# Self-attention of a decoder layer: weights times values and row sums in four 32-column strips

## The chip, the core and the metric

The kernel runs on one core of a Trainium2 chip. A core has five engines that run their own instruction streams and wait for each other by semaphores: TensorE (PE in the profile; its weight loads are shown as PEld), VectorE (DVE), ScalarE (ACT), GpSimd (POOL) and SyncE (SP), which here only issues DMAs. TensorE multiplies a stationary operand (up to 128 x 128, loaded ahead) with a moving one and writes into PSUM, eight banks of 512 fp32 for each of 128 partitions; the others work from SBUF, and VectorE and ScalarE from PSUM too. The metric is device time in microseconds.

## The reference

One decoder layer in fp32 on `x` of 2 x 512 x 256: windowed self-attention, cross-attention to 2 x 1024 context rows, and a mixture of 32 experts with two shared ones. Only the first part is touched:

```python
q = (x @ Wq.T).reshape(B, T, 16, 16)            # 16 heads of 16
k, v = split(x @ Wkv.T)                         # 4 key/value heads of 16, each serves 4 query heads
q, k = rope(q / (norm(q) + EPS)), rope(k / (norm(k) + EPS))
mask = (cols <= rows) & (cols > rows - 128)
attn = softmax(where(mask, q @ k.T / 4, -inf))
y = (attn @ v).reshape(B, T, 256)
x = x + y @ Wproj.T
```

## The kernel before, in words

Each engine's program is written out by hand, and so is its order; nothing schedules it. The kernel has three stages: self-attention (to about 173 us of the span), cross-attention, experts. The change lies in the first.

Self-attention starts with the normalisation of `x` on VectorE (`stats`, `mv`, `ve`, `sd`, `rstd`, then `xn`, L940 to L956), transposes of `xn` on TensorE (L1341) and the q, k, v projections (L1737 to L1739, a helper that makes three fp32r products of high and low parts). Beside it GpSimd splits the weights `wqkv` and `wp` into high and low parts (L420, L422, L428, L430) and, between the two, clears `va` and sets its columns of ones (L423, L426).

Then comes the attention loop, once for each batch (`Fori(0, B)`), written out over 16 units n: tile t = n // 4 of 128 queries and key/value head g = n % 4, which serves four query heads. A tile needs its own 128 keys and, for t > 0, the 128 keys before. For each unit:

- TensorE: scores of unit n + 1 (`scores`, L1381 to L1386, keys on the partitions of the result, 64 rows deep), transposes of the rotated q and k of the next tile (`turn_heads`, L1371, in the units with g < 3), and weights times values of unit n (`weigh`). With g = 2 the output projection of the tile before (`project_y`) follows.
- ScalarE: exponential of unit n + 1 into `E` (L683), half of the transposed heads (`even_heads`, L673, L675), with g = 1 the values of a later tile placed in `va` (`place_v`, L664) and `yh`, with g = 3 the high parts `hl` of the rotated q and k (`high_heads`, L656, L657), and `copy_out` of unit n.
- VectorE: the window mask on the older half of `E` (`mask_unit`), the other half of the transposed heads, normalisation and cosine of q and k, and for each pair of heads `divide`, `low_y` and the residual.
- GpSimd: the sine part of the rotation and the low parts of `hl` (L453), and pieces of the split of the context.

`va` holds, for each tile, head g and each r of the four query heads, a stationary block of 128 columns: the 16 values at columns 16 r to 16 r + 15 of the first 64, ones at the same place of the second 64, zeros elsewhere. So four products with the four query heads' weights add up in one bank of 128 partitions: rows 0 to 63 are the four heads' results, rows 64 to 127 the row sums, each repeated 16 times. `copy_out` takes both halves to `y` and `rowsum` in SBUF, at the rows of the head pair, and `divide` makes the reciprocal and the product there. The bank is `n % 2`; it is free again when `copy_out` has run (`y_ok`).

An fp32 product in the code, such as those of `weigh`, stands in the trace as two matmuls and two weight loads; the listings of the program show it as one row.

## Time and profile before

| | |
|---|---|
| timed runs, median (lowest to highest of 3) | 1015.89 us (1015.83 to 1017.35) |
| profiled execution, first to last instruction (span) | 1014.7 us |
| TensorE busy, weight loads busy | 928.7 us (92%), 740.5 us (73%) |
| VectorE, ScalarE, GpSimd busy | 688.5, 617.7, 342.5 us |
| attention loop, first batch, first `weigh` to last | 58.9 to 109.4 us: PE busy 46.35 of 50.50, DVE 29.39, ACT 33.19, POOL 17.57 |
| attention loop, second batch | 116.9 to 167.6 us: PE 46.52 of 50.70, DVE 29.40, ACT 33.08, POOL 17.61 |

The profiled execution gives only its span as its own time; the timed runs also hold what lies around it. Busy is the time in which an engine has at least one instruction at work. Durations of matmuls overlap, since a matmul is still on its way through the array when the next one starts: how fast they follow each other is read from the distance of their starts. TensorE's clock is granted at full (2.4 GHz, shown as 1.0) or half (1.2 GHz); the mean over the span is 0.971.

### The profile page before, as it was taken

How to read it: one execution, taken by the hardware profiler on the slowest of the kernel's cores; microseconds unless marked ns; L12 is line 12 of the kernel's file. 1: busy time of each engine (PE TensorE's matmuls, PEld its weight loads, DVE VectorE, ACT ScalarE, POOL GpSimd, SP SyncE). 2: the span in 40 equal slices, each digit the busy share in tenths (PEclk: the TensorE clock that was granted, in tenths of full speed). 3: DMA queues.
4: the chain of work that ended last, by engine and by line, in shares of the span. 5: the costliest groups of instructions: out<-in, count | busy, mean ns of one | idle time of the engine just before them, and what ended most of it. 6: DMA issues, size and time to landing. Idle time of an engine off the chain costs nothing.

```text
span 1014.7 us, 16469 instructions
## 1 busy us (share of the span) xinstructions
PE 928.7 (92%) x4996; PEld 740.5 (73%) x4996; DVE 688.5 (68%) x1022; ACT 617.7 (61%) x1156; POOL 342.5 (34%) x423
## 2 busy tenths in 40 slices
PE   2489897699999999999999999897899999999997
PEld 2357686488787778788787778596677777777775
DVE  6446555788888888888888888555655555555554
ACT  1466655598899898898899898744222222222222
POOL 5133334052232424242232422163244433433440
PEclk9779998799999999999999999899999999999999
DMA  4000000000000000000000000201011111111111
GB/s 146 0 1 1 1 0 0 1 16 17 1 16 0 16 0 16 0 0 16 0 0 0 0 0 1 60 6 32 32 47 47 47 44 35 46 47 47 47 31 42
DMA packets 10778, 21.62 MB, mean 21 GB/s; under 512 B 2465, under 2 KB 5153, under 8 KB 10530
## 3 DMA queue, kind: packets, MB, share of 16 engines
q1 hardware_dynamic: 10754, 21.32, 6.7%
q8 instruction: 13, 0.21, 0.1%
q14 instruction: 11, 0.09, 0.0%
HBM read 20.27 MB, written 1.05 MB: 21 GB/s over the span
## 4 chain that ended last, share of the span: by engine, by line
PE 62%; DVE 15%; issue 12%; ACT 8%; POOL 2%; DVEq 0%; DMA 0%; ACTq 0%; POOLq 0%; SPq 0%
PE banks L1739 8%; PE banks L1737 8%; PE banks L1738 8%; PE banks L1501 6%; DVE nmax L1141 3%; PE banks L1512 3%; DVE pT_l L1147 3%; PE banks L1697 3%; PE banks L1513 3%; PE banks L1699 3%; PE banks L1698 3%; PE banks L1491 3%; PE banks L1394 3%; PE banks L1492 2%; DVE k_st L1136 2%
## 5 line engine op out<-in xcount | busy, mean ns | idle before, releaser
L1147 DVE TENSOR_TENSOR pT_l<-banks,pT_h 128x512 fp32r<-128x512 f32 x256 | 168.0, 687 | 60.3 <-ACT pT_h L762 56.0
L1141 DVE TENSOR_REDUCE nmax<-banks 128x1 f32<-128x1024 f32 x128 | 156.7, 1224 | 9.6 <-PE banks L1492 3.5
L1501 PEld LDWEIGHTS banks<-ident,probs 128*128 128x128 f32 x1024 | 121.3, 140 | 46.5 <-DVE pT_l L1147 22.1
L1501 PE MATMUL banks<-ident,probs 128*128 128x128 f32 x1024 | 149.9, 274 | 5.1 <-DVE pT_l L1147 2.6
L762 ACT ACTIVATE pT_h<-banks 128x512 fp32r<-128x512 f32 x256 | 144.7, 597 | 9.2 <-PE banks L1501 4.9
L756 ACT ACTIVATE probs<-banks,nmax 128x1024 f32<-128x1024 f32 x128 | 142.7, 1115 | 6.3 <-DVE nmax L1141 5.2
L1512 PE MATMUL banks<-pT_h,v_hl 128*128 128x512 f32 x256 | 120.7, 471 | 3.6 <-DVE pT_l L1147 3.3
L1737 PE MATMUL banks<-nT_h,wf_h 128*128 128x512 f32 x272 | 118.8, 437 | 1.6 <-DVE hid L1269 1.6
L885 ACT ACTIVATE hid_h<-hid 128x512 fp32r<-128x512 f32 x68 | 43.0, 632 | 123.6 <-DVE hid L1272 111.9
L532 POOL TENSOR_TENSOR o_all<-o_all,o_low 64x512 f32 (+1 forms) x32 | 41.2, 1286 | 205.9 <-ACT o_low L769 205.9
L1739 PE MATMUL banks<-nT_h,wf_l 128*128 128x512 f32 x272 | 107.5, 395 | 0.0
L1491 PE MATMUL banks<-k_st,q_hh 128*128 128x512 f32 x256 | 103.3, 403 | 4.5 <-DVEq L1129 4.3
L1738 PE MATMUL banks<-nT_l,wf_h 128*128 128x512 f32 x272 | 106.5, 392 | 0.0
L583 POOL CAST wf_h<-wf_raw 128x512 fp32r<-128x512 f32 x64 | 44.5, 695 | 180.3 <-PE banks L1699 119.5
L1492 PE MATMUL banks<-k_st,q_ll 128*128 128x512 f32 x256 | 101.4, 396 | 0.0
L1513 PE MATMUL banks<-pT_l,v_hl 128*128 128x512 f32 x256 | 100.8, 394 | 0.0
L1274 DVE TENSOR_TENSOR hid_l<-hid,hid_h 128x512 fp32r<-128x512 f32 x68 | 67.2, 988 | 47.5 <-ACT hid_h L885 47.5
L881 ACT ACTIVATE sg<-banks 128x512 f32<-128x512 f32 x68 | 40.6, 596 | 88.9 <-PE banks L1739 88.9
L1263 DVE TENSOR_TENSOR gc<-banks,sg 128x512 f32<-128x512 f32 x64 | 44.3, 692 | 68.8 <-ACT sg L881 66.6
L590 POOL TENSOR_TENSOR wf_l<-wf_raw,wf_h 128x512 fp32r<-128x512 f32 x68 | 69.0, 1015 | 11.5 <-POOL wf_h L583 11.5
L1512 PEld LDWEIGHTS banks<-pT_h,v_hl 128*128 128x128 f32 x256 | 48.4, 189 | 17.0 <-DVE pT_l L1147 15.5
L1737 PEld LDWEIGHTS banks<-nT_h,wf_h 128*128 128x128 f32 x272 | 52.0, 191 | 12.0 <-DVE hid L1269 2.5
(237 smaller groups left out, 1976.8 us busy)
## 6 DMA issues: line engine op xcount, KB each, us to landing
wf_raw<-wf_dram SPq DMA_DIRECT2D x34, 384.0 KB, 3.0
wraw<-wx_dram SPq DMA_DIRECT2D x8, 384.0 KB, 3.0
x_sb<-x_dram SPq DMA_DIRECT2D x2, 512.0 KB, 4.0
ctxT<-ctxT_dram SPq DMA_DIRECT2D x1, 1024.0 KB, 7.9
out_dram<-y_out SPq DMA_DIRECT2D x4, 256.0 KB, 2.5
sel<-sel_dram SPq DMA_DIRECT2D x1, 768.0 KB, 6.7
wqkv<-wqkv_dram SPq DMA_DIRECT2D x1, 384.0 KB, 6.0
wp<-wp_dram SPq DMA_DIRECT2D x1, 256.0 KB, 6.5
```

The lines of the kernel that those rows point to most:

```text
L756: act.activation(probs[:, h, q], banks[:, S_BANK + 2 * (q % 2):S_BANK + 2 * (q % 2) + 2] .rearrange("p a n -> p (a n)"), ACT.Exp, bias=nma ...
L762: act.activation(pT_h[:, kb % 4], banks[:, PT_BANK + kb % 2], ACT.Copy).then_inc(pTh_ok, 1)
L1141: dve.tensor_reduce(nmax[:, h * QB + q:h * QB + q + 1], banks[:, S_BANK + 2 * (q % 2):S_BANK + 2 * (q % 2) + 2] .rearrange("p a n -> p (a ...
L1147: dve.tensor_tensor(pT_l[:, kb % 4], banks[:, PT_BANK + kb % 2], pT_h[:, kb % 4].bitcast(F32), ALU.subtract).then_inc(pTl_ok, 1)
L1491: pe.matmul(dst, q_hh[:, b, h, q * P:(q + 1) * P], keys, start=True, stop=False)
L1492: mm = pe.matmul(dst, q_ll[:, b, h, q * P:(q + 1) * P], keys, start=False, stop=True)
L1501: mm = pe.transpose(banks[:, PT_BANK + kb % 2, q * P:(q + 1) * P], probs[:, h, q, kb * P:(kb + 1) * P], ident[:])
L1512: pe.matmul(banks[:, O_BANK], v, pT_h[:, kb % 4], start=(kb == 0), stop=False)
L1513: mm = pe.matmul(banks[:, O_BANK], v, pT_l[:, kb % 4], start=False, stop=(kb == KB - 1))
L1737: pe.matmul(dst, ah, bh, start=(k == 0), stop=False)
L1738: pe.matmul(dst, ah, bl, start=False, stop=False)
L1739: mm = pe.matmul(dst, al, bh, start=False, stop=(k == n - 1))
```

## The change

`weigh` no longer uses one block of 128 stationary columns. The stationary operand is 32 columns wide, and the result of query head r goes to partitions 32 r to 32 r + 31 of the bank: four strips. The values stand in `vz`: 32 columns for each tile and head, the 16 values in the first half for even g and in the second half for odd g, zeros in the other. The ones stand in `onez` in the same two ways. So two heads g, g + 1 add up in one bank (`g // 2`), results in columns 0 to 127 and row sums in columns 128 to 255. Each set of one key tile is now four products with `vz` and four with `onez`. `copy_out` and the semaphore `y_ok` are gone: `divide` takes the reciprocal from the bank and multiplies from the bank, and the bank is free when it has been divided (`yn_ok`). The rows of `wp` are put in the new order of heads ahead of the launch. GpSimd clears `vz` and `onez` instead of `va`.

```diff
-        va = sa("va", [P, TILES, NKV, REP, 2 * GW], F32)
+        vz = sa("vz", [P, TILES, NKV, 2 * HD], F32)
+        onez = sa("onez", [P, 2, 2 * HD], F32)
...
-            pool.memset(va[:], 0.0).then_inc(ones_ok, 1)
-            pool.wait_ge(ones_ok, 1)
-            for r in range(REP):
-                pool.memset(va[:, :, :, r, GW + r * HD:GW + (r + 1) * HD], 1.0).then_inc(ones_ok, 1)
+            pool.memset(vz[:], 0.0).then_inc(ones_ok, 1)
+            pool.memset(onez[:], 0.0).then_inc(ones_ok, 1)
+            pool.wait_ge(ones_ok, 2)
+            for half in range(2):
+                pool.memset(onez[:, half, half * HD:(half + 1) * HD], 1.0).then_inc(ones_ok, 1)
...
-                for r in range(REP):
-                    last = act.activation(va[:, t % TILES, :, r, r * HD:(r + 1) * HD],
-                                          qkv[:, tile, QKC:QKV].rearrange("p o (g d) -> p (o g) d", g=NKV), ACT.Copy)
+                for odd in range(2):
+                    last = act.activation(vz[:, t % TILES, odd:NKV:2, odd * HD:(odd + 1) * HD],
+                                          qkv[:, tile, QKC:QKV].rearrange("p o (g d) -> p (o g) d", g=NKV)[:, odd:NKV:2],
+                                          ACT.Copy)
...
-                act.wait_ge(pv_done, unit + 3)
-                rows = slice(GW * (g % 2), GW * (g % 2) + GW)
-                act.activation(rowsum[rows, t % 2, g // 2], banks[GW:2 * GW, n % 2, 0:P], ACT.Copy)
-                act.activation(y[rows, t % 2, g // 2], banks[0:GW, n % 2, 0:P], ACT.Copy).then_inc(y_ok, 1)
...
-                    dve.wait_ge(y_ok, b * UNITS + t * NKV + 2 * k + 4)
-                    dve.reciprocal(rowsum[:, t % 2, k], rowsum[:, t % 2, k]).then_inc(rec_ok, 1)
+                    dve.wait_ge(pv_done, b * UNITS + t * NKV + 2 * k + 4)
+                    dve.reciprocal(rowsum[:, k], banks[:, k, P:2 * P]).then_inc(rec_ok, 1)
                     dve.wait_ge(rec_ok, count)
-                    dve.tensor_tensor(y[:, t % 2, k], y[:, t % 2, k], rowsum[:, t % 2, k], ALU.mult).then_inc(yn_ok, 1)
+                    dve.tensor_tensor(y[:, t % 2, k], banks[:, k, 0:P], rowsum[:, k], ALU.mult).then_inc(yn_ok, 1)
...
-                pe.wait_ge(y_ok, b * UNITS + n + 1)
-                for r in range(REP):
-                    mm = pe.matmul(banks[:, n % 2, 0:P], va[:, t, g, r], E[:, n % 2, 1, r, :], start=(r == 0),
-                                   stop=(t == 0 and r == REP - 1))
+                if g % 2 == 0:
+                    pe.wait_ge(yn_ok, b * UNITS // 2 + n // 2 + 1)
+
+                def strips(tile, own):
+                    for at, weights in ((0, vz[:, tile, g]), (P, onez[:, g % 2])):
+                        for r in range(REP):
+                            mm = pe.matmul(banks[32 * r:32 * r + 32, g // 2, at:at + P], weights, E[:, n % 2, own, r, :],
+                                           start=(own == 1 and g % 2 == 0 and at == 0),
+                                           stop=(g % 2 == 1 and own == (0 if t else 1)), skip_group_check=True)
+                    return mm
+
+                mm = strips(t, 1)
                 if t:
                     pe.wait_ge(mask_ok, b * (UNITS - NKV) + n - NKV + 1)
-                    for r in range(REP):
-                        mm = pe.matmul(banks[:, n % 2, 0:P], va[:, t - 1, g, r], E[:, n % 2, 0, r, :], start=False,
-                                       stop=(r == REP - 1))
+                    mm = strips(t - 1, 0)
                 mm.then_inc(pv_done, 1)
```

TensorE's program at the first unit of the second tile, before (scores, transposes of the next tile, then the two sets; ISA and REGISTER_ALU rows are semaphore and register work):

```order
L1381 MATMUL banks<-qT,kT 128x512
L1384 MATMUL banks<-qT,kT 128x512
L1386 MATMUL banks<-causal,identb 128x512
L1365 ISA
L1367 REGISTER_ALU
L1371 MATMUL banks<-ident,hl 128x128 x4
L1391 REGISTER_ALU
L1394 MATMUL banks<-E,va 128x128 x4
L1397 ISA
L1399 MATMUL banks<-E,va 128x128 x4
```

and the same place of the changed program:

```order
L1373 MATMUL banks<-qT,kT 128x512
L1376 MATMUL banks<-qT,kT 128x512
L1378 MATMUL banks<-causal,identb 128x512
L1357 ISA
L1359 REGISTER_ALU
L1363 MATMUL banks<-ident,hl 128x128 x4
L1383 REGISTER_ALU
L1385 REGISTER_ALU
L1390 MATMUL banks<-E,vz 32x128 x4
L1390 MATMUL banks<-E,onez 32x128 x4
L1397 ISA
L1390 MATMUL banks<-E,vz 32x128 x4
L1390 MATMUL banks<-E,onez 32x128 x4
```

Nothing else moved on TensorE: each row of four products has become two, and the wait for the bank stands at every second unit. GpSimd's program at the start, before:

```order
L422 TENSOR_TENSOR wqkv_l<-wqkv,wqkv_h 128x768
L423 MEMSET va 128x8192
L426 MEMSET va 128x16x16 x4
L428 CAST wp_h<-wp 128x512
L430 TENSOR_TENSOR wp_l<-wp,wp_h 128x512
```

and of the changed program:

```order
L422 TENSOR_TENSOR wqkv_l<-wqkv,wqkv_h 128x768
L423 MEMSET vz 128x512
L424 MEMSET onez 128x64
L427 MEMSET onez 128x16 x2
L429 CAST wp_h<-wp 128x512
L431 TENSOR_TENSOR wp_l<-wp,wp_h 128x512
```

The order is the same; the cleared tile has 512 columns for 8192.

## Rows read from the trace of the kernel before

**Rows 1.** The page's first line.

```profile
span 1014.7 us, 16469 instructions
```

**Rows 2.** Chain of waits, 0 to 20 us: start us, us, what.

```profile
10.83 6.64 DVE sd L951
```

**Rows 3.** Timeline of GpSimd at the start: start us, us, instruction [idle before].

```profile
8.77 1.80 POOL L422 TENSOR_TENSOR wqkv_l<-wqkv,wqkv_h 128x768 fp32r<-128x768 f32 x1
10.51 6.92 POOL L423 MEMSET va<- 128x8192 f32 x1
...
18.51 0.66 POOL L428 CAST wp_h<-wp 128x512 fp32r<-128x512 f32 x1
19.25 1.27 POOL L430 TENSOR_TENSOR wp_l<-wp,wp_h 128x512 fp32r<-128x512 f32 x1
```

**Rows 4.** Timeline of TensorE, one tile of the loop.

```profile
84.80 1.06 PE L1394 MATMUL banks<-E,va 128*128 128x128 f32 x8
85.69 1.06 PE L1399 MATMUL banks<-E,va 128*128 128x128 f32 x8
86.68 0.50 PE L1381 MATMUL banks<-qT,kT 64*128 64x512 f32 x1
87.02 0.39 PE L1384 MATMUL banks<-qT,kT 64*128 64x512 f32 x1
87.34 0.39 PE L1386 MATMUL banks<-causal,identb 128*128 128x512 bf16 x1
87.57 0.60 PE L1371 MATMUL banks<-ident,hl 128*128 128x128 f32 x4
88.01 1.06 PE L1394 MATMUL banks<-E,va 128*128 128x128 f32 x8
...
98.49 0.63 PE L1371 MATMUL banks<-ident,hl 128*128 128x128 f32 x4 [1.09 <-POOL hl L453]
```

**Rows 5.** TensorE's waits, 58 to 175 us: total us, times, longest.

```profile
PE banks L1371 <- POOL hl L453: 8.3, 6, 2.0
PE banks L1737 <- DVE yl L1040: 5.9, 2, 3.0
```

**Rows 6.** Timeline of ScalarE and GpSimd in a tile's fourth unit.

```profile
95.59 0.62 ACT L656 ACTIVATE hl<-rb 128x512 fp32r<-128x512 f32 x1
...
96.56 1.69 POOL L453 TENSOR_TENSOR hl<-rb,hl 128x512 fp32r<-128x512 f32 x2 [4.97 <-ACT hl L657]
```

**Rows 7.** Timeline of VectorE: `xn` of the first and of the second batch.

```profile
18.10 1.22 DVE L956 TENSOR_SCALAR xn<-x_sb,mv,rstd 128x256 f32 x2 [0.40 <-DVE rstd L952]
...
29.69 0.74 DVE L956 TENSOR_SCALAR xn<-x_sb,mv,rstd 128x256 f32 x2
```

**Rows 8.** Timeline at the end of the first batch.

```profile
110.37 0.27 ACT L692 ACTIVATE rowsum<-banks 64x128 f32<-64x128 f32 x1 [1.96 <-PE banks L1399]
...
110.95 0.95 DVE L1033 RECIPROCAL rowsum<-rowsum 128x128 f32<-128x128 f32 x1 [2.10 <-ACT y L693]
```

**Rows 9.** Lines L1582, L1676: ns min/median/max, first and last start us; then L1676's timeline.

```profile
L1582 PE MATMUL banks<-bo,ones x8: 587/606/1056, 650.1 to 653.6; 1*128 1x512 f32 x8
...
L1676 PE MATMUL banks<-ident,lgT x8: 214/222/223, 705.0 to 705.4; 32*128 32x32 f32 x8
...
704.96 0.65 PE L1676 MATMUL banks<-ident,lgT 32*128 32x32 f32 x8 [0.77 <-ACT lgT L895]
```

**Rows 10.** Timeline of TensorE at the router's logits.

```profile
693.75 0.28 PE L1598 MATMUL banks<-wo_h,on_l 128*128 128x256 f32 x1
693.87 0.40 PE L1618 MATMUL banks<-nT_h,wg_h 128*32 128x512 f32 x1
694.10 0.40 PE L1618 MATMUL banks<-nT_h,wg_l 128*32 128x512 f32 x1
```

**Rows 11.** Second batch, 127.3 to 130.5 us: busy times, PEclk; chain of waits there.

```profile
127.30:130.50 3.20, 3.20 (x17) 3.20 (x16) 2.25 (x4) 0.59 (x1) 1.27 (x3) 0.50 0.00 0
...
127.45 1.71 PE banks L1394 x8
```

More of the change, by code:

```diff
@@ L111, in mk_decoder @@
         kT = sa("kT", [64, TILES, NKV, P], F32R)
-        va = sa("va", [P, TILES, NKV, REP, 2 * GW], F32)
+        vz = sa("vz", [P, TILES, NKV, 2 * HD], F32)
+        onez = sa("onez", [P, 2, 2 * HD], F32)
         E = sa("E", [P, 2, 2, REP, P], F32)
         y = sa("y", [P, 2, KC, P], F32)
-        rowsum = sa("rowsum", [P, 2, KC, P], F32)
+        rowsum = sa("rowsum", [P, KC, P], F32)
         yh = sa("yh", [P, KC, P], F32R)
@@ L326, in mk_decoder @@
         pv_done = sem("pv_done")
-        y_ok = sem("y_ok")
         yh_ok = sem("yh_ok")
@@ L373, in _ @@
             sp.sem_inc(pv_done, 2)
-            sp.sem_inc(y_ok, 2)
+            sp.sem_inc(yn_ok, 2)
             sp.dma_start(ctxT[:], ins["ctxT"]).then_inc(ctx_in, 16)
@@ L618, in copy_yh @@
             def copy_yh(b, t):
-                act.wait_ge(yn_ok, (b * TILES + t + 1) * KC)
+                act.wait_ge(yn_ok, (b * TILES + t + 1) * KC + 2)
                 if t:
@@ L684, in exp_unit @@
                                ACT.Exp, scale=SCALE_A).then_inc(exp_ok, 1)
-            def copy_out(unit, n):
-                t, g = n // NKV, n % NKV
-                act.wait_ge(pv_done, unit + 3)
-                rows = slice(GW * (g % 2), GW * (g % 2) + GW)
-                act.activation(rowsum[rows, t % 2, g // 2], banks[GW:2 * GW, n % 2, 0:P], ACT.Copy)
-                act.activation(y[rows, t % 2, g // 2], banks[0:GW, n % 2, 0:P], ACT.Copy).then_inc(y_ok, 1)
-            act.wait_ge(ones_ok, REP + 1)
+            act.wait_ge(ones_ok, 4)
             for f in range(2):
@@ L715, in _ @@
                         high_heads(b * TILES + t + 2, t + 2)
-                    copy_out(b * UNITS + n, n)
                 copy_yh(b, TILES - 1)
@@ L1031, in divide @@
                     count = (b * TILES + t) * KC + k + 1
-                    dve.wait_ge(y_ok, b * UNITS + t * NKV + 2 * k + 4)
-                    dve.reciprocal(rowsum[:, t % 2, k], rowsum[:, t % 2, k]).then_inc(rec_ok, 1)
+                    dve.wait_ge(pv_done, b * UNITS + t * NKV + 2 * k + 4)
+                    dve.reciprocal(rowsum[:, k], banks[:, k, P:2 * P]).then_inc(rec_ok, 1)
                     dve.wait_ge(rec_ok, count)
-                    dve.tensor_tensor(y[:, t % 2, k], y[:, t % 2, k], rowsum[:, t % 2, k], ALU.mult).then_inc(yn_ok, 1)
+                    dve.tensor_tensor(y[:, t % 2, k], banks[:, k, 0:P], rowsum[:, k], ALU.mult).then_inc(yn_ok, 1)
                 def low_y(t):
                     dve.wait_ge(yh_ok, b * TILES + t + 1)
-                    dve.wait_ge(yn_ok, (b * TILES + t + 1) * KC)
+                    dve.wait_ge(yn_ok, (b * TILES + t + 1) * KC + 2)
                     dve.tensor_tensor(yl[:], y[:, t % 2], yh[:].bitcast(F32), ALU.subtract).then_inc(yl_ok, 1)
@@ L1578, in _ @@
             pe.wait_ge(wo_ok, PAIRS)
-            pe.wait_ge(ones_ok, REP + 2)
+            pe.wait_ge(ones_ok, 5)
             pe.wait_ge(bo_in, 16)
@@ L1788 @@
         "wqkv": np.concatenate([a["L0_attn_Wq"], a["L0_attn_Wkv"]], axis=0).T,
-        "wp": a["L0_attn_Wproj"].T,
+        "wp": a["L0_attn_Wproj"].T.reshape(KC, 2, REP, HD, C).transpose(0, 2, 1, 3, 4).reshape(C, C),
         "ctxT": a["ctx_512"].reshape(B * M, CD).T,
```

## The prediction

> **What bounds the kernel now.** I read four views, in this order. The summary line gives 1014.7 us of span [rows 1]; the three timed runs have a median of 1015.9 us, so 1.2 us lie around the span, and I add differences to 1015.9. Next the chain of waits over the first 20 us, since the change rewrites what GpSimd clears at the start. VectorE's `sd` at L951 works on 8 columns and stands there with 6.64 us [rows 2]. GpSimd's clearing of `va` (8192 columns) runs from 10.51 to 17.43 us [rows 3], and `sd`, which begins at 10.83, ends at 17.46. `xn` of 256 columns takes 0.37 us in a free stretch [rows 7], so 8 columns should take less, by my estimate 0.2. So VectorE is held until GpSimd is done, and every first step of the kernel (normalisation, transposes, projections) stands behind it. It is the one item of the start that has nothing to do with matmuls.
>
> Then the timeline of TensorE over one tile of 128 queries in the attention loop, from its first set at 84.80 to the transposes of the next tile at 98.49. TensorE goes from one group to the next without a gap: three score matmuls, two to four transposes, then `weigh` in two sets (L1394 own keys, L1399 previous keys) [rows 4]. A set is eight matmul instructions; L1399 starts 0.89 us after L1394, 0.111 us for each. The only idle time is 1.09 us ahead of the transposes that open a tile. The table of waits says what it is: six waits for GpSimd's `hl`, 8.3 us in both batches together, and two waits for `yl` at the ends of the batches, 5.9 us [rows 5]. The wait for `hl` ends a chain that starts in the fourth unit of a tile: scores, exponential, `hl` on ScalarE at 95.59, its low part on GpSimd from 96.56 to 98.25 [rows 6]. TensorE's `weigh` of that fourth unit lies beside this chain. So: TensorE's time is the time of the loop, except for the fourth unit of a tile, which has 1.09 us to spare (about 2 us in the first tile of a batch, as 8.3 − 4 × 1.09 leaves 3.9 for two). ScalarE and VectorE are not the bound here, and what is taken off ScalarE in mid-loop is worth nothing.
>
> **What is removed.** *The clearing of `va`.* The new `vz` has 512 columns, a sixteenth of 8192: 6.92 / 16 = 0.43 us, some 0.5 with a start-up [rows 3]. `sd` then ends near 11.05 instead of 17.46, 6.4 us earlier. What is late next: `wp_h` (0.66) and `wp_l` (1.27) move forward too, to about 11.5 and 12.3, against the first two `xn`. Before, the first two `xn` ran against `wp_h` and took 1.22 together, where two in a free stretch take 0.74 [rows 7]. That 0.5 us is in the old time as well and may double; I take 0.5 us off for it: −5.9 us. Bounds: −6.4 when nothing meets; −4.5 when both `xn` stand behind both operations (6.4 − 0.66 − 1.27). The next thing on this path that could be late, GpSimd's `wqkv_l` for the projections, is done at 10.57 [rows 3], so all that follows moves forward.
>
> *The copies out of the accumulator* (L692, L693). Within the loop their 0.55 us per unit lie on ScalarE, beside TensorE: 0. At the end of a batch they are on the path: TensorE's last set ends near 110.35, ScalarE copies from 110.37, VectorE's 0.95 us of reciprocal start at 110.95 [rows 8], and `yh`, `yl` and the projection follow. Straight from the accumulators the reciprocal can start at about 110.37: −0.58, twice, −1.2 us. Reading 128x128 from PSUM instead of SBUF I cost at nothing (bounds: 0 to 0.3 us for each of the 2 divisions that end a batch). In mid-loop `weigh` has a new wait, at every second unit: the bank must have been divided, and behind it on TensorE stand the set and all that follows. The bank opens again two units after it was closed, VectorE divides one unit after; the unit between is 3.2 us (84.80 to 88.01 [rows 4]), the reciprocal and product take 0.95 and about 0.3. The wait is covered, by some 2 us.
>
> **What is added.** Each set becomes 8 products in the program (4 of `vz`, 4 of `onez`) instead of 4. In the trace each fp32 product is two matmul instructions, so a set has 16 in place of 8. Does their time double? An fp32 matmul streams its columns twice: with 512 columns it takes about 0.59 us, where an fp32r matmul of the same width takes 0.39 [rows 9, 10], 0.2 more, one more pass. At 128 columns two passes are the 0.107 us that fill the pitch of 0.111. So narrower weights (32 columns for 128) save nothing by themselves: the pitch is that of the moving columns. One behind the other, a set costs 16 × 0.111 = 1.78 us, +0.89. That is the upper bound. If the four strips, which have their own columns of the array and their own output partitions, run side by side, only the two instructions of one product must follow each other, and the next strip starts with the second of them. Then what limits is how fast instructions can start: the fastest row of this trace, eight transposes of 32 columns in 0.65 us with 0.22 for one, is (0.65 − 0.22) / 7 = 0.061 us apiece [rows 9]. 16 × 0.062 = 0.99 us, +0.10 for a set. A lower bound, with the starts free: the strips follow each other at the pitch of one instruction, 8 × 0.111 = 0.89, ±0. A real gain (two products in each strip, all four abreast, 4 × 0.111 = 0.44 us) is excluded while matmuls start in program order, since every second instruction has to wait for its own strip.
>
> No row of this trace has two strips at work. I take +0.10, by the row of small matmuls, since nothing in the data makes one strip wait for another.
>
> The Trainium skill (TensorE: Matmul & The Clock Gate, "Measured speedup vs the span model") says that matmuls on different column groups run concurrently, with starts about 4 ns apart, and that three of them came out 2.38 times faster. By that a set would be about 8 × 0.111 + 8 × 0.004 = 0.92 and the sum near 1010; no run here shows it yet.
>
> Sets on the path: in the first tile of a batch three of one set, in the second and third tiles three of two, in the last tile four of two (nothing covers the last unit there): 3 + 6 + 6 + 8 = 23, in two batches 46. 46 × 0.10 = +4.6 us. The fourth units of the other tiles grow by 0.2 and have 1.09 to spare.
>
> *The change of shape.* In the loop a matmul of 64 rows follows one of 128 and costs extra: L1384 to L1386 is 0.32 where L1386 to L1371 is 0.23, and L1381 to L1384 is 0.34 [rows 4], about 0.1 for each change. Entering strips is one more change for each unit. For columns the trace has a row: the router's matmuls with 32-column weights (L1618) start 0.12 after their forerunner and 0.23 apart, no more than their neighbours [rows 10]. I take 0; the upper bound is 0.21 for each of the 26 units on the path plus 0.1 for the six exits into `project_y`, 6.1 us.
>
> The Trainium skill (TensorEngine Tiling (Array Packing), "Key Properties") says that a change of tiling mode drains the TensorEngine. The row changes above agree with that; the step into L1618, at 0.12 us, does not.
>
> **The sum.** 1015.9 − 5.9 − 1.2 + 4.6 + 0 = 1013.4 us.
>
> **The rivals.** *A, the strips do not overlap (slower).* Every set costs 1.78: 46 × 0.89 = 40.9; the fourth units of the second and third tiles grow by 1.78 against 1.09 to spare, 4 × 0.69 = 2.8. 1015.9 − 7.1 + 43.7 = 1052.5 us. For it: all matmul starts in this trace are at least their streaming time apart, in every shape, and the L1618 matmuls do not overlap either. Against it: those are all in one and the same place of the array, so they had no choice. It turns slower as soon as a set costs more than 0.89 + 7.1 / 46 = 1.04 us.
>
> *B, overlap, but each entry into strips drains.* +6.1 on the forecast: 1019.5 us. For it: the 0.1 of the row changes; against it: L1618.
>
> *C, overlap with free starts.* The sets cost what they did: 1015.9 − 7.1 = 1008.8 us. For it: the weight loads are small and can be issued while the array streams; against it: 32 instructions of load and matmul per set have to be dispatched, and the fastest pair that I found in the trace is 0.061.
>
> *D, the clock.* Both batches have a stretch at half clock (granted 0.5: 1.2 GHz in place of 2.4) after TensorE waited; a set there takes 1.71 us [rows 11] in place of 0.89, and some two sets fall into it. One such stretch more or less is worth 1.5 us, and shifting the program by 6 us may do either. That is a part of each case's own width.
>
> *E, the start does not move*, because VectorE's hold has another cause than the clearing: 1013.4 + 5.9 = 1019.3 us. The ends (17.43 and 17.46) speak strongly against it.
>
> **How the numbers follow.** Forecast (+0.10) 0.40, C 0.16, B 0.12, A 0.29, E 0.03. The likeliest case alone, with D and the bounds of the start, is 1010.5 to 1017. The 8-in-10 range has to reach A, so 1008 to 1054; below and above it I leave some 0.14. A difference of 0.2% (2.0 us) is what a measurement of this kernel can tell. Faster by more than that is under 1013.9: 0.6 of the forecast and all but little of C, 0.24 + 0.15, plus 0.02 from the rest, 0.41. Slower is over 1017.9: all of A, two thirds of B and E, 0.29 + 0.10, 0.39. Between them 0.20.
>
> **What would show it.** `sd` under 0.6 us and the first transpose near 12.5 to 13 us show the start. The distance between the starts of `vz` and `onez` in one set, half a set, decides the rest: 0.5 us is the forecast, 0.89 is A, 0.44 is C. A gap ahead of the first strip of each unit shows B. The waits for `hl` should shrink to about 0.9 us (A: vanish outside the first tiles). At the ends of the batches the reciprocal should follow TensorE's last matmul with no ScalarE operation between. The forecast is wrong if a set costs over 1.04 us, or if `xn` meets GpSimd for more than 2 us.

## The result and the profile after

| | median (lowest to highest) | against before, 95% interval |
|---|---|---|
| changed kernel, first timing | 1008.32 us (1003.1 to 1019.09, 4 runs) | 0.9912 [0.9885, 0.994] |
| the same kernel, second timing | 1009.11 us (1004.94 to 1014.1, 12 runs) | 0.9946 [0.9927, 0.9964] |

The change makes the kernel faster by 5.5 to 7.5 us (0.5 to 0.9% by the ratios). The forecast was 1013.4 us with a range of 1008 to 1054: the direction is right, the median of the first timing lies at the lower edge of the range, and the size was missed. The runs of one and the same program spread by 16 us, and they lie in the order of their mean granted clock: 1003.1 at 0.964, 1007.9 at 0.958, 1019.1 at 0.945. Before there was no such spread (1015.29 to 1017.35). The profiled execution of the first timing is its slowest, the one of 1019.1 us, which the ratio and its interval leave out; so I read places from it, and sums from the second timing's (span 1009.9 us, clock 0.954).

The page of the changed kernel, first timing (span, busy times, clock in 40 slices), against [rows 1]:

```profile
span 1017.3 us, 17262 instructions
PE 931.5 (92%) x5444; PEld 724.0 (71%) x5444; DVE 684.8 (67%) x1022; ACT 596.5 (59%) x1072; POOL 336.4 (33%) x422
PEclk9668767799999999999999999999999999999999
```

The attention loops lie in the third to seventh slice, and there the clock is low. The start, against [rows 2, 3, 7]; first VectorE, then GpSimd (start us, us, instruction, idle time before it):

```profile
10.48 0.32 DVE L943 TENSOR_SCALAR sd<-sd 128x8 f32<-128x8 f32 x1
...
11.44 1.68 DVE L948 TENSOR_SCALAR xn<-x_sb,mv,rstd 128x256 f32 x2 [0.40 <-DVE rstd L944]
```

```profile
10.16 0.53 POOL L423 MEMSET vz<- 128x512 f32 x1
...
10.93 0.61 POOL L429 CAST wp_h<-wp 128x512 fp32r<-128x512 f32 x1
11.62 1.35 POOL L431 TENSOR_TENSOR wp_l<-wp,wp_h 128x512 fp32r<-128x512 f32 x1
```

`sd` went from 6.64 to 0.32 us. The two `xn` now meet `wp_h` and `wp_l` and take 1.68 where they took 1.22. One unit of the loop at full clock, TensorE, against [rows 4]:

```profile
86.96 0.50 PE L1373 MATMUL banks<-qT,kT 64*128 64x512 f32 x1
87.30 0.39 PE L1376 MATMUL banks<-qT,kT 64*128 64x512 f32 x1
87.63 0.39 PE L1378 MATMUL banks<-causal,identb 128*128 128x512 bf16 x1
87.85 0.38 PE L1363 MATMUL banks<-ident,hl 128*128 128x128 f32 x2
88.17 0.42 PE L1390 MATMUL banks<-E,vz 128*32 128x128 f32 x8
88.41 0.40 PE L1390 MATMUL banks<-E,onez 128*32 128x128 f32 x8
88.63 0.40 PE L1390 MATMUL banks<-E,vz 128*32 128x128 f32 x8
88.85 0.40 PE L1390 MATMUL banks<-E,onez 128*32 128x128 f32 x8
```

`vz` and `onez` start 0.24 and 0.22 us apart, so a set of 16 matmul instructions takes 0.46 and 0.44 us; the old set took 0.89. Taken one by one, the records show four starts 7 ns apart and the next four 0.11 to 0.13 us behind the first. The records do not name the strip; by the program each strip has four instructions in a set, and a set lasts as long as four in a row. The strips run four abreast, and the starts cost next to nothing. The waits of TensorE in the loops, second timing, against [rows 5] (total us, times, longest):

```profile
PE banks L1363 <- POOL hl L454: 15.3, 6, 2.7
PE banks L1735 <- DVE yl L1032: 4.8, 2, 2.4
```

The wait for `hl` grew from 8.3 to 15.3 us. Its chain in a tile's fourth unit, second timing, against [rows 6]: ScalarE, GpSimd, VectorE's mask product, which begins while GpSimd works, then TensorE:

```profile
90.37 0.30 ACT L658 ACTIVATE hl<-rb 128x128 fp32r<-128x128 f32 x1
```

```profile
90.82 2.17 POOL L454 TENSOR_TENSOR hl<-rb,hl 128x512 fp32r<-128x512 f32 x2 [3.98 <-ACT hl L658]
```

```profile
91.98 0.69 DVE L1018 TENSOR_TENSOR E<-E,window 128x512 f32<-128x512 f32 x1 [0.97 <-ACT E L685]
```

```profile
90.50 0.39 PE L1378 MATMUL banks<-causal,identb 128*128 128x512 bf16 x1
93.28 0.63 PE L1363 MATMUL banks<-ident,hl 128*128 128x128 f32 x4 [2.39 <-POOL hl L454]
```

The end of the first batch, second timing, against [rows 8], TensorE and VectorE:

```profile
102.31 0.40 PE L1390 MATMUL banks<-E,onez 128*32 128x128 f32 x8
105.13 0.39 PE L1735 MATMUL banks<-wp_h,yh 128*128 128x256 f32 x1 [2.42 <-DVE yl L1032]
```

```profile
102.78 0.96 DVE L1025 RECIPROCAL rowsum<-banks 128x128 f32<-128x128 f32 x1 [0.37 <-PE banks L1390]
```

No ScalarE operation stands between the last matmul and the reciprocal, and the wait for `yl` is 2.4 us where it was 3.0. The reciprocal takes 0.96 from PSUM and 0.95 from SBUF.

Where the time went, from the second timing's profile against that of before. "Both loops" is the time from the first `weigh` of a batch to its last, summed over the two batches; half clock is the time in it for which the records grant 0.5.

| kernel | first `xn` transpose | both loops | half clock in them | wait for `hl`, both batches | timed |
|---|---|---|---|---|---|
| before | 18.8 us | 103.4 us | 7.0 us | 8.3 us | 1015.9 |
| after, first timing | 11.9 | 115.0 | 64.0 | 15.4 | 1008.3 |
| after, second timing | 12.1 | 107.7 | 44.1 | 15.3 | 1009.1 |
| after, wait filled | 12.1 | 90.2 | 0 | 4.9 | 1001.5 |
| before, `hl` earlier | 17.8 | 92.3 | 3.5 | 0 | 1004.6 |
| after, `hl` earlier | 11.8 | 83.2 | 6.9 | 2.7 | 988.8 |
| after, products twice | 12.0 | 109.0 | 8.7 | 9.1 | 1016.1 |

### The profile page after: what moved, and what is told of

The parts are those of the page before. It is cut to its first block, busy times and chain, and to the rows that moved or that the text cites. A ratio compares the mean times of both kernels' runs of the same rounds, so it can differ in the third digit from the quotient of the medians.

```text
span 1017.3 us, 17262 instructions
## 1 busy us (share of the span) xinstructions
PE 931.5 (92%) x5444; PEld 724.0 (71%) x5444; DVE 684.8 (67%) x1022; ACT 596.5 (59%) x1072; POOL 336.4 (33%) x422
## 4 chain that ended last, share of the span: by engine, by line
PE 62%; DVE 14%; issue 12%; ACT 8%; POOL 2%; DVEq 0%; DMA 0%; ACTq 0%; POOLq 0%; SPq 0%
PE banks L1735 8%; PE banks L1737 8%; PE banks L1736 8%; PE banks L1499 6%; PE banks L1390 3%; DVE nmax L1133 3%; PE banks L1510 3%; DVE pT_l L1139 3%; PE banks L1695 3%; PE banks L1511 3%; PE banks L1697 3%; PE banks L1696 3%; PE banks L1489 3%; PE banks L1490 3%; DVE k_st L1128 2%
## 5 line engine op out<-in xcount | busy, mean ns | idle before, releaser
L591 POOL TENSOR_TENSOR wf_l<-wf_raw,wf_h 128x512 fp32r<-128x512 f32 x68 | 69.0, 1016 | 11.5 <-POOL wf_h L584 11.5
L1510 PEld LDWEIGHTS banks<-pT_h,v_hl 128*128 128x128 f32 x256 | 48.4, 189 | 17.0 <-DVE pT_l L1139 15.5
```

What stands on the lines that cost most here:

```text
L1510: pe.matmul(banks[:, O_BANK], v, pT_h[:, kb % 4], start=(kb == 0), stop=False)
```

## The experiments

Before, timed beside each group of kernels on the same chip, had 1014.66 us (the first four kernels below), 1015.37 (the next four), 1016.06 (the three behind them) and 1016.12 (the last).

**The same kernel again.** No edit.

> The changed kernel once more, for its spread and a second profile. Theory W (the longer waits for hl lower the granted clock) and theory N (the narrow, four-abreast strips themselves lower it) both expect what was seen: 1003 to 1010 us, sometimes near 1019, a clock of about 0.65 to 0.85 over the attention loop where the kernel before has 0.97, and a time that goes with the mean clock of the run: the more half-clock stretches, the longer. If the time did not go with the clock, both would be wrong.

Measured: 1009.11 us, ratio 0.9946 [0.9927, 0.9964]. Readings are above. Single runs: 1004.94 at clock 0.963, 1008.4 at 0.958, 1011.06 at 0.956, 1014.1 at 0.951.

**The high and low parts of the next queries one unit earlier**, in the changed kernel and in the one before. The same two lines move in both:

```diff
+                    if g == 2:
+                        high_heads(b * TILES + t + 2, t + 2)
...
-                    if g == 3:
-                        high_heads(b * TILES + t + 2, t + 2)
```

> The changed kernel with ScalarE's high parts of hl one unit earlier (third unit instead of fourth), so that GpSimd's low part no longer lies behind the fourth unit's exponential. Both theories: TensorE's waits for hl in the loop (2.7 us for each tile) fall under 1 us. Theory W: with them the clock stays at 1.0 in the loop but for the batch ends, and the time falls to about 990 to 998 us (8 waits of 2.7 us gone, less what other chains take, and the half-clock cost gone). Theory N: the clock in the loop stays near 0.7 to 0.8 and the time falls only by part of the waits, to about 1000 us.

> The kernel before with the same move of the high parts of hl and nothing else. It has 8.3 us of these waits in the loop and its clock is 0.97 there. Both theories: about 6 to 8 us less than the kernel before, 1008 to 1010 us, clock as before. It says what the move is worth without strips.

Measured: the changed kernel 988.75 us, 0.9728 [0.9714, 0.9742]; the one before 1004.64, 0.9902 [0.9887, 0.9916]. The move is worth 10 us without the strips and 20 with them, and the strips are worth 15.9 us once it is made, where they are worth 5.5 alone. Both are more than was expected: 6 to 8 us without strips, and no less than 990 us with them. TensorE's waits in the loops of the first of the two:

```profile
PE banks L1735 <- DVE yl L1032: 5.6, 2, 2.8
PE banks L1363 <- DVE qT L1004: 3.5, 8, 0.5
PE banks L1363 <- POOL hl L454: 2.7, 5, 0.8
```

The long wait is gone, and half clock in the loops is back at 6.9 us. A middle tile takes 11.5 us, where before had 14.15. What TensorE waits for now, by 0.3 to 0.8 us at a time, is `qT` from VectorE and `hl` from GpSimd; that VectorE bounds this loop is not shown (see "The key copies" below). The two engines slow each other. VectorE's mask product takes 0.69 us alone. While it lies beside two-input operations of GpSimd, either it or the other is longer, or both:

```profile
72.97 1.25 DVE L1018 TENSOR_TENSOR E<-E,window 128x512 f32<-128x512 f32 x1 [0.60 <-ACT E L685]
...
79.42 0.66 DVE L1018 TENSOR_TENSOR E<-E,window 128x512 f32<-128x512 f32 x1
...
82.69 0.97 DVE L1018 TENSOR_TENSOR E<-E,window 128x512 f32<-128x512 f32 x1 [0.94 <-ACT E L685]
```

```profile
78.97 1.85 POOL L448 TENSOR_TENSOR rb<-ra,rb 128x320 f32<-128x320 f32 x1 [0.49 <-DVE ra L996]
81.83 2.14 POOL L454 TENSOR_TENSOR hl<-rb,hl 128x512 fp32r<-128x512 f32 x2 [1.01 <-ACT hl L658]
```

`hl` takes 2.14 where [rows 6] has 1.69, beside a mask product of 0.97. `rb` takes 1.85 where it takes 0.91 in the kernel before (at 90.67), and the mask product beside it, at 79.42, keeps its 0.66; other operations of VectorE lie beside `rb` there too.

**Work in the wait.** In the changed kernel, eight matmuls of 512 columns whose result nothing reads, ahead of the transposes that open a tile:

```diff
+                        if g == 0:
+                            for _ in range(8):
+                                pe.matmul(banks[:, 2, :], identb[:], causal[:].unsqueeze(1).broadcast_to([P, REP, P]),
+                                          start=True, stop=True)
                         turn_heads(f + 1, t + 1, g)
```

> The changed kernel with eight additional full-width bf16 matmuls of 512 columns (1.7 us at full clock) in the first unit of each tile, ahead of the wait for hl, into the bank of the transposes, which overwrite them: results are not used, nothing is left out. Theory W: TensorE has work where it waited, the clock in the loop rises to above 0.9, and the time falls to about 1000 us though work was added. Theory N: the clock stays low in the strips' units, at half clock the additional matmuls take 3.4 us and stick out beyond the wait, and the time is 1008 to 1015 us.

Measured: 1001.48 us, 0.9871 [0.9857, 0.9886]. One place of its TensorE:

```profile
87.69 1.89 PE L1425 MATMUL banks<-causal,identb 128*128 128x512 bf16 x8
90.19 0.63 PE L1363 MATMUL banks<-ident,hl 128*128 128x128 f32 x4 [0.61 <-POOL hl L454]
```

The useful work starts no earlier, and 1.89 us of useless work more than pay: the loops have no half clock at all and take 90.2 us in place of 107.7. 17.5 us for 44.1 us of half clock is 0.40 us lost for each. The single runs say the same without this kernel: in the 16 runs of the changed kernel, half clock over the whole span goes from 72 to 112 us by their mean clocks, and the time follows with 0.39 us for each. In the spans the gain is 10.9 us (1009.9 and 999.0) and not 17.5, since the useless work of each batch's first tile lies ahead of its first `weigh`: the loops begin 2.1 us later, and the turn between them is 3.3 us longer. The kernel also gives the strips' worth at full clock: a middle tile takes 13.0 us against 14.15.

**The clearing put back.** The changed kernel with the early `hl`, and a clearing of 8192 columns of a tile that nothing uses:

```diff
+            pool.memset(spare[:], 0.0)
             pool.memset(vz[:], 0.0).then_inc(ones_ok, 1)
```

> The changed kernel with the early hl (e2, 988.8 us and steady) and, at the old place, GpSimd clears an unused tile of 8192 columns again. Theory: the hold of VectorE is the start's gain. Then sd or the first xn takes 6 to 7 us again and the time rises by 5.5 to 6.5 us, to 994 to 995.5. Rival (the start gains nothing at the end because a later wait takes it up): within 1 us of e2.

Measured: 992.35 us, 0.9781 [0.9762, 0.98], against 988.75 us and 0.9728 for the kernel without it. From its chain of waits at the start, and the GpSimd row beside it:

```profile
10.63 7.20 DVE sd L945
```

```profile
10.31 6.92 POOL L424 MEMSET spare<- 128x8192 f32 x1
```

The hold is back, and the first `xn` transpose moves from 11.8 to 18.9 us. The cause of `sd` in [rows 2] is the clearing by its width, and not who waits for it. The whole is worth less than the 7 us at the start: in the profiles the two spans differ by 1.8 us (989.6 and 987.8), and the loops are 2 us shorter with the clearing (81.2 and 83.2). Part of what is given back is clock: the whole span has 51.2 us at half clock with the clearing and 58.2 without, 7.0 × 0.40 = 2.8 us by the price above. Where the other 2.5 us are given back I have not settled.

**The order of a strip's products.** Values and sums of each strip next to each other in the program:

```diff
-                    for at, weights in ((0, vz[:, tile, g]), (P, onez[:, g % 2])):
-                        for r in range(REP):
+                    for r in range(REP):
+                        for at, weights in ((0, vz[:, tile, g]), (P, onez[:, g % 2])):
```

> e2 with the loops in a set exchanged: for each strip the vz and then the onez product, so that the products of one strip stand next to each other. Theory (matmuls start in program order and wait only for their own strip, so four abreast needs neighbours in different strips): fewer run side by side, a set takes 0.7 to 0.9 us instead of 0.45 and the time rises by 8 to 15 us over e2. Rival (the array finds work for a free strip by itself): a set stays at 0.45 and the time at 988 to 990.

Measured: 987.93 us, 0.9726 [0.971, 0.9742], the same as without this edit (988.75). The timeline of a unit:

```profile
75.07 0.45 PE L1390 MATMUL banks<-E,vz 128*32 128x128 f32 x8
75.31 0.42 PE L1390 MATMUL banks<-E,onez 128*32 128x128 f32 x8
75.53 0.44 PE L1390 MATMUL banks<-E,vz 128*32 128x128 f32 x8
75.75 0.44 PE L1390 MATMUL banks<-E,onez 128*32 128x128 f32 x8
```

The program alternates `vz` and `onez`; the records show all eight instructions with `vz` ahead of those with `onez`, the four starts now 13 ns apart. A product that waits for its own strip is passed by the products of other strips. Starts in the order of the program, the premise of the forecast's exclusion, do not hold across strips.

**A longer wait without strips.** The kernel before, with two copies on ScalarE ahead of `high_heads`, into a tile that is free there:

```diff
                     if g == 3:
+                        for k in range(2):
+                            act.activation(sq[:, 2 * k:2 * k + 2], wqkv[:, :, 0:QKC], ACT.Copy)
                         high_heads(b * TILES + t + 2, t + 2)
```

> The kernel before with 1.5 us of additional copies on ScalarE (into a tile that is not used any more) ahead of the high parts of hl in the fourth unit of each tile. TensorE's wait for hl grows from 1.09 to about 2.6 us, as long as in the changed kernel, but its matmuls stay the wide ones. Theory W (the wait alone lowers the clock): half-clock stretches all through the loop, clock there under 0.85, and the time rises by 12 us of waits and 10 us or more for the clock. Theory N (it takes the narrow strips with the wait): clock stays at 0.97, the time rises by 10 to 13 us only.

Measured: 1026.45 us, 1.011 [1.0093, 1.0127]. The six waits for `hl` sum to 15.8 us, as long as with strips, and half clock in the loops rises from 7 to 24 us, not to 44 or 64. So neither theory's clock came: the wait costs clock by itself, and it is not all.

**Work at the ends of the batches.** The changed kernel with the early `hl`, and ten of the same idle matmuls ahead of the last `project_y` of a batch:

```diff
+                for _ in range(10):
+                    pe.matmul(banks[:, 2, :], identb[:], causal[:].unsqueeze(1).broadcast_to([P, REP, P]),
+                              start=True, stop=True)
                 project_y(b, TILES - 1)
```

> e2 with ten full-width bf16 matmuls of 512 columns (2.1 us at full clock) ahead of the last output projection of each batch, where TensorE waits 2.8 us for yl and its clock then drops for 6.8 us. Results are not used. Theory W: the drop goes away at the end of the first batch and shortens at the second, 2 to 6 us less than e2, 983 to 987 us, below both kernels. Rival (the drop comes from something else): as e2, 988 to 990.

Measured: 987.87 us, 0.9725 [0.9705, 0.9744]: no gain over 988.75 that can be told. The 6.8 us of half clock at 96.7 are gone, but 17.1 us in one piece follow at 146.1, where two pieces together had the same. Theory W's 983 to 987 us did not come.

**Shorter `weigh` without strips.** The kernel before, with its values and exponentials in fp32r, one matmul instruction for a product in place of two:

```diff
-        va = sa("va", [P, TILES, NKV, REP, 2 * GW], F32)
-        E = sa("E", [P, 2, 2, REP, P], F32)
+        va = sa("va", [P, TILES, NKV, REP, 2 * GW], F32R)
+        E = sa("E", [P, 2, 2, REP, P], F32R)
...
```

> The kernel before with va and E stored as fp32r, so that weigh's products round their inputs to fewer bits and need one matmul instruction each instead of two; the stationary blocks stay 128 columns wide, and copy_out and the wide clear stay. A set should take about 0.45 us, as long as four strips abreast, and the waits for hl should be 2.4 to 2.8 us as in the changed kernel. Theory N (narrow strips lower the clock more than wide matmuls of the same duration): half-clock time in the two loops stays under 15 us and the time is near 1015.4 - 10 = 1005 us. Theory S (it is the share of waiting in a tile that has become short, whatever the matmuls): half-clock time in the loops of 40 us or more, as in the changed kernel, and the time is about 1012 to 1018 us, since it does not have the earlier start.

Measured: 1033.62 us, 1.0178 [1.0161, 1.0195], with half the instructions in `weigh`. Neither number was near. Busy times by window (TensorE, weight loads, VectorE, ScalarE, GpSimd, then the clock):

```profile
90.00:100.00 10.00, 10.00 (x38) 7.72 (x37) 4.98 (x10) 4.76 (x13) 1.92 (x3) 0.50 0.01 2
```

and what TensorE waited for there:

```profile
PE banks L1371 <- POOL hl L453: 6.1, 6, 2.5
```

Of 120.8 us in the loops 114 are at half clock, in two pieces, 85.3 us from 39.9 on, so from the projections to past the turn of the batches, and 68.3 us from 132.1 on, in the second loop. From 70 us on TensorE is busy in 9.4 to 10 of each 10 us of the loops (8.6 from 60 to 70), since at half clock the set takes 0.89 us again and the wait for `hl` is 0.56 us in a middle tile. So waits are not needed for the clock to stay low: this loop, with half the matmul instructions in `weigh`, came in at half clock and stayed there. Whether it would keep the full clock once it had it, no run shows.

**Work in a busy place.** The changed kernel, ten idle matmuls in the second unit of each tile, none in the wait:

```diff
+                if k == 1 and not isinstance(f, int):
+                    for _ in range(10):
+                        pe.matmul(banks[:, 2, :], identb[:], causal[:].unsqueeze(1).broadcast_to([P, REP, P]),
+                                  start=True, stop=True)
```

> The changed kernel with ten full-width bf16 matmuls of 512 columns (2.1 us at full clock) in the second unit of each tile, where TensorE does not wait; their results are overwritten. The wait for hl stays at 2.4 us and over, but the tile gets longer: about 15.1 us at full clock. Against e4, which has nearly as much of this work inside the wait. Theory S or W (the wait has to be filled): half-clock stretches stay, 15 us or more in the loops, and the time is 1015 to 1022 us. Rival (any additional wide work keeps the clock up): none or under 8 us of half clock in the loops, tiles of 15.1 us, the time about 1006 to 1010 us.

Measured: 1022.06 us, 1.0064 [1.0048, 1.0081]. The waits for `hl` stay (15.5 us), half clock in the loops falls from 44.1 to 27.2 us, and the loops take 118.0 us, 10.3 more than in the second timing. The work buys some clock here too; outside the wait it costs more than it buys.

**The key copies on ScalarE.** The changed kernel with the early `hl`; the odd heads' `kT` is copied by ScalarE and no longer by VectorE:

```diff
+                    high = banks[64:P, 2, :].rearrange("p (h n) -> p h n", n=P)
+                    act.activation(kT[:, t % TILES, 1:NKV:2], high[:, 0:NKV // 2], ACT.Copy).then_inc(odd_ok, 1)
...
-                else:
-                    dve.tensor_copy(kT[:, t % TILES, 1:NKV:2], src[:, 0:NKV // 2]).then_inc(odd_ok, 1)
```

> e2 (strips, early hl) with VectorE's half of the k copies (0.42 us for each tile) moved to ScalarE. In e2 VectorE is busy nearly without a break and TensorE waits for its qT. If VectorE is what bounds the loop of e2, a tile gets 0.3 to 0.4 us shorter and the time falls 2 to 3 us under e2, to 985 to 987 us; if it is another chain, it stays at 988 to 990.

Measured: 993.16 us (987.1 to 993.47), 0.9759 [0.9726, 0.9792]. A middle tile takes 11.5 us as without the edit (73.25 to 84.78), and TensorE waits for VectorE's `qT` 3.5 us as there. The copy was not what the queries waited for. Most of the time above 988.75 is clock: half clock over the whole span is 65.1 us against 58.2, nearly all of the difference behind the start of the cross attention (20.3 and 14.4), which is 2.8 us of the 3.6 by which the spans differ; and the one run at a clock of 0.974 has 987.1.

**Every product twice.** The changed kernel with twice the products; sums and values both double, so the quotient is the same:

```diff
-                    for at, weights in ((0, vz[:, tile, g]), (P, onez[:, g % 2])):
+                    for again, at, weights in ((0, 0, vz[:, tile, g]), (0, P, onez[:, g % 2]),
+                                               (1, 0, vz[:, tile, g]), (1, P, onez[:, g % 2])):
...
```

> The changed kernel, with every product of the strips done twice (values and row sums both, so their quotient stays what it is). A set then has 32 matmul instructions, four strips abreast, and should take 2 x 0.44 = 0.89 us at full clock, as the eight full-width instructions of the kernel before did; the wait for hl that opens a tile should shrink from 2.4-2.8 us to about 1.1, and the rest is the changed kernel. Two theories of the clock: G, the strips lose clock because they leave TensorE with less to do between longer waits: half clock in the two attention loops falls back from 44 to 64 us to near the 7 us of the kernel before, and the time is that of the kernel before less what start and batch ends gave, 1015 - 6.7 - 1.3 = 1007 us (1005 to 1010), although twice the products are computed, so no slower than the changed kernel itself (1008 to 1009). H, narrow strips as such cost clock: half clock stays at 40 us or more, and the added 46 x 0.45 = 21 us less the 8 us of waits they fill come on top of 1009: 1018 to 1024 us.

Measured: 1016.13 us (1013.75 to 1018.87), 1.0002 [0.999, 1.0015] against 1016.12. A unit of it:

```profile
83.28 0.60 PE L1363 MATMUL banks<-ident,hl 128*128 128x128 f32 x4
83.81 0.42 PE L1391 MATMUL banks<-E,vz 128*32 128x128 f32 x8
84.06 0.40 PE L1391 MATMUL banks<-E,onez 128*32 128x128 f32 x8
...
85.70 0.49 PE L1373 MATMUL banks<-qT,kT 64*128 64x512 f32 x1
```

Of the two theories on the clock, that narrow strips cost clock as such falls: half clock in the loops is 8.7 us with twice the strips' products. The time of 1007 us did not come, however. From the transposes to the first `vz` are 0.53 us where [rows 4] has 0.44, so entry into strips costs 0.09 us (0.10 in the units where scores stand ahead). Leaving them for the scores costs no more than leaving the old set: 0.11 us over the pitch (0.33 from the last `onez` to the scores, less 0.22) against 0.10 (0.99 less 0.89); leaving them for `project_y` costs 0.17 more. The middle tile from 79.96 to 94.59 takes 14.63 us against 14.15: four entries, 0.4, and the one exit into `project_y`, 0.17, less 0.10 by a wait for `hl` that is shorter there (0.99 against 1.09). The loops are 5.6 us longer than before in all: by my estimate from these rows, 3.0 for 30 entries, 1.0 for six exits, 0.8 for the waits for `hl` (9.1 and 8.3) and 0.7 for 1.7 us more of half clock. One stretch of 2.8 us at the turn of the batches stands under "issue" in the waits, that is, nothing shown was waited for. In the profiles it is 2.2 us faster than before (1012.5 and 1014.7), in the timing the same.

## Why the prediction was right and where it was wrong

**The start: right.** Forecast −5.9; the first `xn` transpose moved from 18.8 to 12.1 us, −6.7. `sd` took 0.32 and 0.17 us where 0.2 was expected, and the two `xn` met GpSimd as foreseen (1.68 and 2.04 us together, in the second timing already against `wqkv_l`). Putting the width back brought a hold of 7.20 us back.

**The ends of the batches: right.** Forecast −1.2. The wait for `yl` went from 2 × 3.0 to 2 × 2.4 us, and the gaps behind the last `weigh` are 1.3 us shorter in sum.

**The price of a set: wrong, and the largest error of the sum.** "+0.10" for a set, and "a real gain … is excluded while matmuls start in program order". Measured 0.44 to 0.46 us in place of 0.99, so −0.44 for a set: on the forecast's own 46 sets that is −20.5 us where it had +4.6. The two premises failed apart. The 0.061 us for a start was read from eight transposes in one place of the array and was no floor for separate strips, where the starts are 7 ns apart. And the order of the program does not hold across strips, as alternating the products showed. The exclusion left a case at 0.44 without any chance, while "what would show it" named the number and gave it to C: C's sum had priced it at 0.89. The 0.92 that the prediction works out from starts 4 ns apart rests on the same premise: it keeps eight pitches of 0.111. Four strips abreast need four, 4 × 0.111 + 16 × 0.004 = 0.51 by those terms.

**The change of shape: close.** Forecast 0, upper bound 0.21 for a unit and 0.1 for an exit into `project_y`. Measured 0.09 to 0.10 for entering and 0.17 for that exit, by the doubled products. Rival B was right in kind and about half its size.

**The fourth unit's slack: wrong in sign.** "The waits for `hl` should shrink to about 0.9 us" followed from the set growing. The chain of scores, exponential and `hl` lies beside the fourth unit's two sets of products. TensorE's part beside it, from the last score matmul ahead of it to the last one behind it, shrank by 0.76 us at full clock (2.76 to 2.00, two sets less the entry). The chain got longer by 0.49 (4.00 to 4.49 from that first matmul to the end of `hl`): GpSimd's `hl` took 2.17 where it took 1.69, and all of the difference is in its second instruction, 0.93 for 0.45, beside which VectorE's mask product at 91.98 now lies. So the transposes stand 1.25 us later behind the last score matmul, and the wait grew by 1.30 (1.09 to 2.39).

A second wait came up that the prediction did not have. The transposes of the third unit now wait for VectorE's `qT`; timeline of the kernel with the wait filled:

```profile
81.84 0.39 PE L1378 MATMUL banks<-causal,identb 128*128 128x512 bf16 x1
82.48 0.41 PE L1363 MATMUL banks<-ident,hl 128*128 128x128 f32 x2 [0.25 <-DVE qT L1004]
```

They start 0.64 us behind the last score matmul, before 0.22. With this a middle tile at full clock adds up (84.34 to 98.49 before, 77.18 to 90.19 in that kernel): eight sets with what follows them −3.3, four entries +0.4, the wait for `qT` +0.4, the projection +0.1, the wait for `hl` +1.25, together −1.15, and 14.15 to 13.0 is what the traces show. Over both loops, at full clock, this came to about −10: 103.4 − 0.40 × 7.0 = 100.6 before, 90.2 with the wait filled. The forecast had +4.6.

**The clock: named, and sized far too small.** Rival D had "one such stretch more or less is worth 1.5 us". Half clock in the loops went from 7.0 to 44.1 us (64.0 in the first timing's profile), and 37.1 × 0.40 = 14.8 us are lost. −10.4 + 14.8 = +4.4, and the loops are 4.3 us longer than before. That the two add up is no check of the 0.40, which comes from the same loops; the 0.39 of the single runs is one. By chance the sum is near what the forecast had for the set, +4.6, by two terms that it did not have. It is by this luck that the total lies in the range at all: with its wait filled or removed the kernel is below 1008 us.

What lowered the clock is shown in part. Filling the wait took half clock from 44.1 to 0, removing it by an earlier `hl` to 6.9, filling the sets again by doubled products to 8.7. A wait of the same length without strips gave 24. Work in another place than the wait left 27. And the fp32r kernel, with half the instructions in `weigh` and shorter waits (6.1 us for the six), stayed at half clock nearly throughout. All of this has one side in common: the granted clock was low where TensorE had less to do in the loop, by waiting or by shorter work. This is argued from these runs together; no single one of them shows it. What measure of it the chip goes by stays open; so does why the single runs of the changed kernel differ (1003.1 to 1019.1), beyond that they follow their clock.

**The total.** Second timing: start −6.7, ends −1.3, loops +4.3 (strips −10.4, clock +14.8), from the last output of the second batch to the end −1.2: −4.9 by the steps, −4.8 by the spans (1009.9 and 1014.7), −5.5 timed. The −1.2 is again mostly clock (9.7 us of half clock behind the first cross-attention score against 14.6), and no step of the forecast. The first timing's −7.5 has its runs from 1003.1 to 1019.1 behind it, and its interval (−11.7 to −6.1 us, about −8.9) hardly meets the other's (−7.4 to −3.7). The chain with its wait is the cause to mend, and the version that does it, strips with `hl` one unit earlier, has 988.75 us, 2.7% under the kernel before.

## What to carry to other kernels

When a change makes TensorE's work shorter, ask first what runs beside that work: a chain through other engines that it covered becomes a wait, and here the wait cost twice, in time and in clock (0.40 us for each us at half clock). Move the head of that chain earlier together with the change; the two were worth 25.9 us together and 5.5 and 10.0 apart. Do not take a floor for starts or for order from instructions that share one place of the array: such a row bounded nothing here for work in separate strips.

## What the runs showed of the hardware

- Four strips of 32 columns with fp32 operands run four abreast: 16 matmul instructions of 128 columns in 0.44 us, starts 7 ns apart (13 ns when the program alternates two products for a strip), where eight full-width instructions take 0.89.
- A product that waits for its own strip is passed by products of other strips that stand behind it in the program.
- GpSimd's clearing of 8192 columns held a VectorE operation on 8 columns for 6.6 to 7.2 us in the kernel before and in the one that has it back. In the kernel before with `hl` earlier `sd` was through in time (1.67 us), and the first `xn` was held instead (timeline of VectorE, two `xn` together):

```profile
11.36 6.77 DVE L956 TENSOR_SCALAR xn<-x_sb,mv,rstd 128x256 f32 x2 [0.40 <-DVE rstd L952]
```

- Where VectorE's mask product and a two-input operation of GpSimd lay beside each other for 0.4 us or more, one or both took longer: up to 1.25 us for 0.69 on VectorE, 0.93 for 0.45 on GpSimd (second instruction of `hl`).
- The granted clock can be at half with TensorE busy all the time: the window of the fp32r kernel above. The doubled products at the full level, for comparison:

```profile
80.00:90.00 10.00, 10.00 (x215) 7.86 (x216) 7.58 (x14) 3.92 (x8) 2.86 (x5) 1.00 0.01 2
```
